# The last round of a recommender's tower, spread over separate PSUM banks

### Which function is being tuned?

```python
z0 = einsum('bid,bjd->bdij', x0, x0)                 # layer 0, 39*39 products
cur0 = relu(einsum('bdk,kl->bld', z0, W0))           # 128 rows
next_h, direct0 = split(cur0, 2, axis=1)
z1 = einsum('bid,bjd->bdij', x0, next_h)             # layer 1, 39*64 products
cur1 = relu(einsum('bdk,kl->bld', z1, W1))
z = sum(concatenate([direct0, cur1], axis=1), axis=-1)   # 64 + 128 = 192 sums
h = concatenate([z, dense_ctx], axis=1)                  # 208
h = relu(h @ W_top1 + b_top1)                            # 512
h = relu(h @ W_top2 + b_top2)                            # 256
y = h @ W_top3
```

### What was edited?

The last round gets code of its own. The four row blocks of its first layer lie in four banks, three of them banks that layer 0 and layer 1 have done with (cur0 and the two of factor); the second layer's two blocks and y take the three banks of zs. The products of top0 are issued inside the last unit's last block of layer 1, between its plain and its split products (last_top0); those of top1 follow the last sum and signal block by block. Each relu waits for its own block; the second layer goes through its inputs block by block (k outside, m inside), each pair of products waiting for one relu; the y products wait for one relu each. Rounds 0 to 6 stay as they are.

```diff
+        top1_ps = [cur0[:, 0:RS], factor[0][:, 0:RS], factor[1][:, 0:RS], mlp_ps[:, 0, :]]
+        top2_ps = [zs[:, 0, 0:RS], zs[:, 1, 0:RS]]
+        y_ps = zs[0:1, 2, 0:RS]
+        LAST = ROUNDS - 1
+        LAST_AT = LAST * RS
...
-            sp.wait_ge(mlp_act, GROUPS * ROUNDS)
+            sp.wait_ge(last_act, GROUPS)
             sp.dma_start(out.rearrange("b o -> o b"), y_sb[:]).then_inc(y_stored, 16)
...
             relu1(UNITS - 1)
-            mlp1(ROUNDS - 1)
-            mlp2(ROUNDS - 1)
-            mlp3(ROUNDS - 1)
+            for m in range(M1):
+                act.wait_ge(last_mm, m + 1)
+                nc.scalar.activation(h1[:, m, :], top1_ps[m], ACT.Relu, bias=bt1_sb[:, m:m + 1]).then_inc(last_act, 1)
+            for m in range(M2):
+                act.wait_ge(last_mm, M1 + m + 1)
+                nc.scalar.activation(h2[:, m, :], top2_ps[m], ACT.Relu, bias=bt2_sb[:, m:m + 1]).then_inc(last_act, 1)
+            act.wait_ge(last_mm, GROUPS)
+            nc.scalar.activation(y_sb[:, LAST_AT:], y_ps, ACT.Copy).then_inc(last_act, 1)
...
                     last.then_inc(zr_used, 1)
+                    if u == UNITS - 1 and t == TJ - 1:
+                        last_top0()
                     pe.wait_ge(hi_made, n + 1)
...
+            def last_top0():
+                pe.wait_ge(sum0_done, UNITS)
+                pe.wait_ge(mlp_act, GROUPS * LAST)
+                for m in range(M1):
+                    nc.tensor.matmul(top1_ps[m], wt1_sb[0:DIRECT_DENSE, 0, m * P:(m + 1) * P], top0[:, LAST_AT:], start=True, stop=False)
...
-            mlp1(ROUNDS - 1)
-            mlp2(ROUNDS - 1)
-            mlp3(ROUNDS - 1)
+            pe.wait_ge(sum1_done, UNITS)
+            for m in range(M1):
+                nc.tensor.matmul(top1_ps[m], wt1_sb[:, 1, m * P:(m + 1) * P], top1[:, LAST_AT:], start=False, stop=True).then_inc(last_mm, 1)
+            for k in range(M1):
+                pe.wait_ge(last_act, k + 1)
+                for m in range(M2):
+                    part = nc.tensor.matmul(top2_ps[m], wt2_sb[:, k, m * P:(m + 1) * P], h1[:, k, :], start=k == 0, stop=k == M1 - 1)
+                    if k == M1 - 1:
+                        part.then_inc(last_mm, 1)
+            for k in range(M2):
+                pe.wait_ge(last_act, M1 + k + 1)
+                last = nc.tensor.matmul(y_ps, wt3_sb[:, k:k + 1], h2[:, k, :], start=k == 0, stop=k == M2 - 1)
+            last.then_inc(last_mm, 1)
```

More of the change, by code:

```diff
@@ L155, in tower @@
         mlp_act = sem("mlp_act")
+        last_mm = sem("last_mm")
+        last_act = sem("last_act")
         y_stored = sem("y_stored")
```

### What does the profiler show before the change?

How to read it: one execution, slowest core, us unless ns; L and a number is a source line. 1 busy time by engine, 2 the same in 40 slices (tenths; PEclk the granted TensorE clock), 3 DMA queues, 4 the chain that set the end, 5 groups by cost and what they waited for, 6 DMA issues and landing times.

```text
span 786.0 us, 7726 instructions
## 1 busy us (share of the span) xinstructions
PE 728.5 (93%) x2480; PEld 448.3 (57%) x2480; DVE 692.1 (88%) x515; ACT 379.3 (48%) x538; POOL 499.7 (64%) x420
## 2 busy tenths in 40 slices
PE   0747699899999999999999999999999999999996
PEld 0314365456666666656666666656666666666654
DVE  1228598999999999999999999999999999999893
ACT  1004345455455555455445555455445555455452
POOL 6765388678667766777667766677667776423230
PEclk9968799999999999999999999999999999999999
DMA  4577789888878777888778877987777877875500
GB/s 122 133 173 195 157 201 209 183 200 194 203 177 194 185 187 177 210 206 190 173 166 192 195 185 172 211 210 187 175 169 193 190 186 174 205 200 128 121 0 0
DMA packets 101836, 136.18 MB, mean 173 GB/s; under 512 B 73148, under 2 KB 79727, under 8 KB 89861
## 3 DMA queue, kind: packets, MB, share of 16 engines
q1 hardware_dynamic: 91252, 131.75, 69.1%
q0 software_dynamic: 10240, 2.64, 3.5%
q10 hardware_dynamic: 304, 1.31, 0.6%
HBM read 127.46 MB, written 8.20 MB: 173 GB/s over the span
## 4 chain that ended last, share of the span: by engine, by line
PE 80%; DMA 8%; DVE 3%; POOL 3%; issue 2%; SPq 2%; ACT 1%; DVEq 0%; POOLq 0%
PE cur L530 18%; PE cur L510 13%; PE cur L537 12%; PE cur L538 12%; PE cur L513 10%; PE cur L544 7%; DMA near<-x_dram 5%; PE cur L520 4%; POOL emb L176 3%; PE mlp_ps L558 2%; PE mlp_ps L566 2%; DMA x_dram<-emb 2%; DVE zr L453 1%; SPq L216 1%; DMA h_dram<-act 1%
## 5 line engine op out<-in xcount | busy, mean ns | idle before, releaser
L176 POOL DMA_INDIRECT emb<-table,ids_sb x320 | 305.8, 956 | 88.2 <-issue 76.5
L185 POOL TENSOR_TENSOR z_plo<-zr,z_hi 128x1024 fp32r<-128x1024 f32 (+1 forms) x96 | 193.7, 2018 | 181.1 <-ACT z_hi L319 151.1
L314 ACT ACTIVATE z_hi<-zs 128x1024 fp32r<-128x1024 f32 (+1 forms) x128 | 145.2, 1135 | 286.5 <-DVE zs L448 286.5
L537 PE MATMUL cur<-z_hi,w_hi 128*128 128x512 f32 x448 | 230.0, 513 | 0.0
L453 DVE TENSOR_TENSOR zr<-feat_rep,factor 128x1536 f32<-128x1536 f32 (+1 forms) x128 | 206.2, 1611 | 0.0
L530 PE MATMUL cur<-zr,w_sb 128*128 128x512 f32 x384 | 187.8, 598 | 7.6 <-DVE zr L453 7.5
L461 DVE TENSOR_TENSOR z_lo<-zs,z_hi 128x1024 fp32r<-128x1024 f32 (+1 forms) x128 | 172.4, 1347 | 9.8 <-PE cur L544 8.6
L448 DVE TENSOR_TENSOR zs<-feat_rep,factor 128x1024 f32<-128x1024 f32 (+1 forms) x128 | 173.4, 1354 | 8.3 <-ACT factor L339 4.7
L538 PE MATMUL cur<-z_hi,w_lo 128*128 128x512 f32 x448 | 178.1, 398 | 0.0
L510 PE MATMUL cur<-z,w_sb 117*128 117x512 f32 x256 | 121.8, 620 | 19.2 <-DVE z L434 19.2
L537 PEld LDWEIGHTS cur<-z_hi,w_hi 128*128 128x128 f32 x448 | 85.0, 190 | 45.9 <-issue 26.2
(11 more groups left out here) (30 smaller groups left out, 321.7 us busy)
## 6 DMA issues: line engine op xcount, KB each, us to landing
feat_rep<-x_dram SPq DMA_DIRECT2D x32, 1280.0 KB, 8.7
hid_rep<-h_dram SPq DMA_DIRECT2D x31, 1024.0 KB, 13.0
near<-x_dram SPq DMA_DIRECT2D x32, 936.0 KB
own<-x_dram SPq DMA_DIRECT2D x32, 234.0 KB
hop<-x_dram SPq DMA_DIRECT2D x32, 234.0 KB
emb<-table,ids_sb POOLq DMA_INDIRECT x320
h_dram<-act SPq DMA_DIRECT2D x30, 128.0 KB, 4.0
x_dram<-emb SPq DMA_DIRECT2D x32, 80.0 KB
```

The costliest lines, as they stand in the source:

```text
L176: nc.gpsimd.indirect_dma_start(emb[q][:, g, :], None, table, bass.IndirectOffsetOnAxis(ids_sb[:, k:k + 1], 0)).then_inc(gathered[q], 16)
L185: nc.gpsimd.tensor_tensor(z_plo[k % PLO_BUFS][:, 0:POOL_LO[t], :], zr[n % ZR_BUFS][:, 0:POOL_LO[t], :], z_hi[n % HI_BUFS][:, DVE_LO[t]:SPL ...
L314: nc.scalar.activation(z_hi[n % HI_BUFS][:, 0:DVE_LO[t], :], zs[:, 0:DVE_LO[t], :], ACT.Copy).then_inc(hi_made, 1)
L537: nc.tensor.matmul(cur1[:], w1_hi[:, S_AT[t] + s, :], z_hi[n % HI_BUFS][:, s, :], start=False, stop=False)
```

### How fast was the old version?

| | |
|---|---|
| time, median of 3 runs (lowest to highest) | 786.66 us (785.48 to 787.22) |
| the profiled execution's own time | 787.82 us |
| its span | 786.0 us |
| TensorE busy | 728.5 us (93%) |
| VectorE busy | 692.1 us (88%) |
| ScalarE busy | 379.3 us (48%) |
| GpSimd busy | 499.7 us (64%) |
| granted TensorE clock from 755 us to the end | 1.00 |

### What was predicted before the run?

The prediction took the chain of the last microseconds as the bound, with TensorE as its limit after the change: 2.8 us gained less 0.94 us added, net -1.9, to 784.8 us; range 783.6 to 786.1.

### Faster or slower?

Change in run time: -0.31%.

The changed kernel takes 784.0 us (median of 15 runs, 781.29 to 785.0), the kernel before in the same series 786.65 us (15 runs, 783.41 to 789.5). The ratio is 0.9969, 95% interval 0.9956 to 0.9982: faster by 1.4 to 3.5 us. In this series single runs of one kernel lie up to 6 us apart, so a median tells little of a change of 2 us; the end of the trace tells it far better. All of the change lies in it. Beside the chain only the last high and low parts are finished there, by ScalarE and VectorE, and in both kernels they are done before TensorE needs them (the last at 773.54 us before the change, where the products on them follow from 774.9 us on).

A forecast was written before the change was run, and what follows sets the result against it.

The forecast's parts named there:

- From the first tower product behind the sum to the y products: Last tower round: 2.96 us to the last second-layer result, 0.44 second relu, 0.39 y: 3.8 for 6.63 us, gain 2.8.
- The step that carried it: Behind the last sum: relus follow every 0.26 us or so, product pairs take 0.47, so TensorE becomes the limit.
- The early products: Four top0 products between the last block's plain and split products, where TensorE has no idle time: 0.94 us delay.
- The way to the other side: In the tower, hand-overs by block overlap nothing: 6.63 us stays, ten new waits cost 0.05 us each, 787.2 us (slower: 0.04).
- The forecast's own two terms: In the last microseconds: 2.8 us gained behind the last sum, 0.94 us added ahead of it, net -1.9 us.

### Why was the prediction right?

The forecast was 784.8 us, 1.9 us less than before; measured were 784.0 us in place of 786.65. "The tail" is the stretch from the start of the plain products of the last unit's last block to the end of the copy of y: it took 12.84 us before and 10.76 us after, 2.08 less. The main cause is the hand-over by blocks in the last tower round: relus and second-layer products start as their own block is done, so that ScalarE works beside TensorE. Two kernels that differ in nothing but these waits (both with the new banks and the new order of products, and with all first-layer products behind the last sum) had tails of 12.71 us (hand-overs by whole layers) and 10.78 us (by blocks): 1.93 of the 2.08 us.

- *From the first tower product behind the sum to the y products, 3.8 us in place of 6.6.* Right: 3.88 us. The step that carried it, that TensorE sets the pace once relus run beside it, shows in the chain, which has no first-layer relu left and 1.63 us of second-layer products in one piece. Holding back the first relus alone until all four blocks were done gave a tail of 11.43 us, 0.67 more. What the other hand-overs earn one by one was not measured. With all of them by whole layers and the early products in place the tail was 14.27 us, of which 1.62 us come from a fall of the granted clock in that run; less these it is 12.65, which leaves 1.22 us for the others together, by subtraction.
- *The early products (the four of top0, issued ahead of the last sum) are moved, not hidden, and delay the chain by 0.94 us.* Right in kind, 0.89 us in size. With these products behind the sum again the tail was 10.78 us, as good as the changed kernel's 10.76. With them behind the last correction products, where TensorE waits for relu and sum, the tail was 9.87 us and the median 783.1 us.
- *The new banks.* The prediction gave them no time of their own, and a kernel with the banks and the new order but with hand-overs by whole layers had a tail of 12.71 us against 12.84, and a ratio of 1.001 (0.9992 to 1.0028). By themselves they are no gain: the old code with one wait moved had 12.69 us. Of why blocks handed over one by one need banks of their own the Trainium skill (PSUM — Partial Sum Buffer, section "PSUM bank collisions raise a hardware error") says that TensorE and ScalarE may not touch the same bank and quadrant at once; no run here shows it, since no kernel with a block-wise hand-over inside one bank has a measured time.
- *The way to the other side: the hand-overs overlap nothing, and ten new waits cost 0.05 us each, 787.2 us.* It did not come about, and where overlap was taken away the new waits cost nothing to be seen: tail 12.71 us with them, 12.69 with the old code and its wait for the sum put last.
- *Missed: the time from the last sum to the first tower product.* The prediction took it as unchanged; it fell from 0.25 to 0.05 us. In the old code a wait for the relus of the round before stood behind the wait for the sum. Putting the sum's wait last in the old code brought the time to 0.14 us; the other 0.09 us are unexplained. The forecast's own two terms measured -2.76 and +0.89, together -1.87 us for the forecast's -1.9; the tail fell by 2.08 because of this third.
- *The 0.6 us between the tail's 2.08 and the medians' 2.65* are less than the 2 us that the interval of the ratio spans. The code ahead of the tail is the same, and the profiled executions of these kernels reached the tail at times from 768.39 to 772.05 us. That they are scatter is argued from this and not shown by itself. So the tail bears the forecast out; with an interval as wide as the effect, that the median came within 0.8 us of it is in part luck.

The Trainium skill (Perfetto Trace Analysis, section "Identifying Performance Opportunities", under "Optimization Strategy") advises to find the gaps on the limiting engine, the semaphore that ends each, and a way to let the dependency start sooner. The trace agrees: TensorE's gap between the first two layers, 1.22 us with 1.15 us of relus in it, closed entirely when the semaphores counted blocks.

### What carries over to other kernels?

At the end of a kernel, where nothing else can fill the engines, split each hand-over between two engines into blocks: here the waits by block alone earned 1.93 us. Two things went with it and were not shown to be needed: a bank for each block, and second-layer products ordered by the block that arrives first; the other order was not run with waits by block. Moving products ahead of a chain is only worth its name if they land in idle time of their engine: the same four products cost 0.89 us in the middle of a busy stretch and nothing when issued 2.3 us later, in a gap. For a change of 2 us under a scatter of 6 us, read a fixed stretch of the trace.

### What did the runs show of the hardware?

In one profiled execution the granted TensorE clock fell from 2.4 to 1.2 GHz in the tail: in the kernel with early products and hand-overs by whole layers, at the start of the second layer. TensorE had idled 1.4 us for relu and sum, worked 1.2 us on the four remaining products, and idled 1.2 us for the relus; the second layer then took 3.69 us in place of 2.07. With eight products (2.04 us) between two such gaps the clock stayed at 2.4 GHz in all three kernels that have them so, one profile each: the kernel before, the same with one wait moved, and the one with new banks and hand-overs by whole layers. The runs of the kernel whose clock fell spread over 8 us (782.52 to 790.63), but those of the kernel before in the same series spread as wide (782.96 to 791.62), so the spread tells nothing of the clock; whether other executions lost it in the same place was not seen, since only one of each kernel has a trace.
